# Second half's w1 and w2 as seven block products per chunk, from units prepared during the first half

## What was changed

The second half's `stage1` keeps 3 of its 32 chunks as they were (`DIRECT`). The other 29 go through a new routine `seven`: the chunk's blocks (two blocks of w1, two of w2) and three sums of them meet the four blocks of x (two halves of the features, two groups of tokens) and their sums in seven products of 4 matmuls, and the four results are put together from them. The 29 units are cast and summed during the first half's `hidden`, one in front of every fourth unit of its ring ("e"), stored in DRAM as bf16 (`w12p`, 7 x 512 columns by 128 partitions) and loaded again in the second half. ScalarE copies three products of each chunk out of PSUM, GpSimd does four of the additions between buffers in SBUF, VectorE does four, of which three write PSUM or read it beside SBUF, and the two gates. The sums of x's blocks (`x1_sums`) are made during the direct chunks, two of them in place after the last direct matmul. The diff, cut to its core:

```diff
+DIRECT = 3
+PREPARED = HC - DIRECT
+SEVEN = (J2, J3, J1, J4, J5, J6, J7)
...
+def ring_of(h):
+    r = []
+    for n in range(128):
+        if h == 0 and n % 4 == 2 and 2 <= n // 4 < 2 + PREPARED:
+            r.append(("e", n // 4 - 2 + DIRECT))
+        r.append(("u", n))
+    return r
...
+    w12p = nc.dram_tensor("w12p", [HC, 128, UNIT], BF16).ap()
...
+
+
+            for c in range(DIRECT, HC):
+                k = c - DIRECT
+                g.wait_ge(s_sn2, k + 1)
+                g.wait_ge(s_sn3, k + 1)
+                if k >= 1:
+                    g.wait_ge(s_y, k)
+                g.tensor_tensor(T_22, sm3(k), sm2(k), ALU.subtract).then_inc(s_t, 1)
+                g.wait_ge(s_sn1, k + 1)
+                g.wait_ge(s_t, k + 1)
+                g.tensor_tensor(sm1(k), sm1(k), T_22, ALU.add).then_inc(s_v, 1)
+                g.wait_ge(s_c21, k + 1)
+                g.wait_ge(s_c12, k + 1)
+                g.wait_ge(s_v, k + 1)
+                g.tensor_tensor(T_22, sm2(k), sm3(k), ALU.subtract).then_inc(s_x, 1)
+                g.wait_ge(s_c22, k + 1)
+                g.wait_ge(s_x, k + 1)
+                g.tensor_tensor(sm1(k), sm1(k), T_22, ALU.add).then_inc(s_y, 1)
...
+            def store_prepared(c):
+                r = TURN[0]["e", c]
+                s_.wait_ge(s_ws, r + 1)
+                s_.dma_start(out=w12p[c], in_=wru(0, r, 0, 7)).then_inc(s_sp, 16)
+
+            def load_prepared(c):
+                if c < 2 * DIRECT:
+                    s_.wait_ge(s_m1, 64 + 2 * (c - DIRECT) + 2)
+                else:
+                    s_.wait_ge(s_q7, c - 2 * DIRECT + 1)
+                if c == DIRECT:
+                    s_.wait_ge(s_sp, 16 * PREPARED)
+                s_.dma_start(out=wrp(c, 0, 7), in_=w12p[c]).then_inc(s_wp[c % 3], 16)
 
             def load_xnat(t):
...
+            for n in range(NS, len(STAGED)):
+                if STAGED[n] == (1, "u", 0):
+                    for c in range(DIRECT, HC):
+                        load_prepared(c)
                 load_chunk(n)
+                if STAGED[n - 2][1] == "e":
+                    store_prepared(STAGED[n - 2][2])
...
-                for m in range(64):
+                for m in range((64, 2 * DIRECT)[h]):
...
+            def seven():
+                def product(c, j):
+                    b, f = PRODUCTS[j]
+                    for i in range(4):
+                        mm = t.matmul(sbank(c, j), wrp(c, b)[:, i * 128:(i + 1) * 128],
+                                      x1f(f, i), start=(i == 0), stop=(i == 3))
+                    return mm
+
+
+
+                for c in range(DIRECT, HC):
+                    k = c - DIRECT
+                    t.wait_ge(s_wp[c % 3], 16 * (c // 3))
+                    if k == 0:
+                        t.wait_ge(s_hv, 64 + 3)
+                    elif k >= 2:
+                        t.wait_ge(s_sl1, k - 1)
+                    product(c, J2).then_inc(s_q2, 1)
+                    if k == 0:
+                        t.wait_ge(s_hv, 64 + 4)
+                        t.wait_ge(s_fs, 4)
+                    else:
+                        t.wait_ge(s_sn2, k)
+                    product(c, J3).then_inc(s_q3, 1)
+                    if k >= 1:
+                        t.wait_ge(s_sn3, k)
+                    product(c, J1).then_inc(s_q1, 1)
+                    if k == 0:
+                        t.wait_ge(s_hv, 64 + 5)
+                        t.wait_ge(s_fs, 5)
+                    else:
+                        t.wait_ge(s_sn1, k)
+                    product(c, J4).then_inc(s_q4, 1)
+                    if k >= 1:
+                        t.wait_ge(s_c21, k)
+                    product(c, J5).then_inc(s_q5, 1)
+                    if k == 0:
+                        t.wait_ge(s_hv, 64 + 6)
+                    else:
+                        t.wait_ge(s_c12, k)
+                    product(c, J6).then_inc(s_q6, 1)
+                    if k >= 1:
+                        t.wait_ge(s_hv, 64 + 2 * c - 1)
+                    product(c, J7).then_inc(s_q7, 1)
...
+                s.wait_ge(s_wl[SLOT[n]], 16 * LOADS[n])
+                if r >= 3:
+                    pk, p = RING[h][r - 3]
+                    if pk == "u":
+                        wait_unit(s, h, p)
+                    else:
+                        s.wait_ge(s_sp, 16 * (p - DIRECT + 1))
...
+                s.copy(wru(h, r, 0, 4), wst(n)).then_inc(s_wc, 1)
...
+            def seven():
+                def silu11(c):
+                    k = c - DIRECT
+                    oc = out_chunk(c)
+                    s.wait_ge(s_c11, k + 1)
+                    s.wait_ge(s_hv, 64 + 2 * c)
+                    s.activation(TS[:, 0:512], sbank(c, J7), AF.Silu, bias=0.0,
+                                 scale=SC[:, oc:oc + 1]).then_inc(s_sl1, 1)
+
+                for c in range(DIRECT, HC):
+                    k = c - DIRECT
+                    oc = out_chunk(c)
+                    s.wait_ge(s_q2, k + 1)
+                    s.wait_ge(s_hv, 64 + 2 * c - 2)
+                    s.copy(sm2(k), sbank(c, J2)).then_inc(s_sn2, 1)
+                    s.wait_ge(s_q3, k + 1)
+                    if k >= 2:
+                        s.wait_ge(s_sl2, k - 1)
+                    s.copy(sm3(k), sbank(c, J3)).then_inc(s_sn3, 1)
+                    s.wait_ge(s_q1, k + 1)
+                    s.copy(sm1(k), sbank(c, J1)).then_inc(s_sn1, 1)
+                    if k >= 1:
+                        silu11(c - 1)
+                    if c >= HC - 2:
+                        cast_unit(1, c - HC + 2)
+                    s.wait_ge(s_c12, k + 1)
+                    s.wait_ge(s_hv, 64 + 2 * c - 1)
+                    s.activation(TS[:, 512:1024], sm3(k), AF.Silu, bias=0.0,
+                                 scale=SC[:, oc:oc + 1]).then_inc(s_sl2, 1)
+                silu11(HC - 1)
...
+                        n = 4 * pi + u + 2
+                        if n < 128:
+                            r = TURN[h]["u", n]
+                            if RING[h][r - 1][0] == "e":
+                                cast_unit(h, r - 1)
+                            cast_unit(h, r)
...
+            def x1_sums(f):
+                if f == 0 or f == 3:
+                    v.wait_ge(s_x1tl, 16)
+                    v.wait_ge(s_xzs[1 if f == 0 else 2], 80)
+                elif f == 4:
+                    v.wait_ge(s_xzs[0], 96)
+                else:
+                    v.wait_ge(s_m1, 64 + 2 * DIRECT)
+                for i in range(4):
+                    a, b, op = {0: (-1, -2, ALU.add), 1: (1, -2, ALU.subtract),
+                                2: (2, -1, ALU.subtract), 3: (-1, 1, ALU.add),
+                                4: (2, -2, ALU.add)}[f]
+                    last = total(x1f(f, i), x1f(a, i), x1f(b, i), op)
+                last.then_inc(s_fs, 1)
+
+
...
+            def sums_second(p):
...
+                total(asum_at(u, 0, i), a11, a22, ALU.add)
+                if u < 3:
+                    total(asum_at(u, 1, i), a12, a22, ALU.subtract)
+                    total(asum_at(u, 2, i), a21, a11, ALU.subtract)
+                total(asum_at(u, 3, i), a11, a12, ALU.add)
+                total(asum_at(u, 4, i), a21, a22, ALU.add).then_inc(s_sa, 1)
...
+            def stage1_second():
+                for m in range(2 * DIRECT - 1):
+                    gate(m, 1)
+                    if m == 1:
+                        final_norm(0, 7)
+                    if m >= 2:
+                        x1_sums((0, 3, 4)[m - 2])
+                x1_sums(1)
+                x1_sums(2)
+                gate(2 * DIRECT - 1, 1)
+
+            def seven():
+                def c11(c):
+                    k = c - DIRECT
+                    v.wait_ge(s_q7, k + 1)
+                    v.wait_ge(s_y, k + 1)
+                    total(sbank(c, J7), sm1(k), sbank(c, J7), ALU.add).then_inc(s_c11, 1)
+
+                def gate11(c):
+                    k = c - DIRECT
+                    oc = out_chunk(c)
+                    v.wait_ge(s_sl1, k + 1)
+                    v.wait_ge(s_c21, k + 1)
+                    v.scalar_tensor_tensor(
+                        r0(oc // 16, 0, oc % 16), sm2(k), SC[:, 32 + oc:33 + oc],
+                        TS[:, 0:512], ALU.mult, ALU.mult).then_inc(s_hv, 1)
+
+                for c in range(DIRECT, HC):
+                    k = c - DIRECT
+                    oc = out_chunk(c)
+                    if c == HC - 1:
+                        weight_sums(1, 0)
+                    if k >= 1:
+                        c11(c - 1)
+                    v.wait_ge(s_q4, k + 1)
+                    v.wait_ge(s_t, k + 1)
+                    total(sm2(k), sm2(k), sbank(c, J4), ALU.add).then_inc(s_c21, 1)
+                    if k >= 1:
+                        gate11(c - 1)
+                    v.wait_ge(s_q5, k + 1)
+                    total(sm3(k), sm3(k), sbank(c, J5), ALU.add).then_inc(s_c12, 1)
+                    v.wait_ge(s_q6, k + 1)
```

(166 more changed lines are left out.)

112 lines of the change are left out of this document (60 added, 52 removed).

## The program it belongs to

```python
x = layernorm(x + attn(x))      # linear attention; the energy sums over all 16,384 tokens
x = layernorm(x + ffn(x))
def ffn(x):                     # x: 16384 x 1024, hidden 4096; all weights -1, 0 or 1
    h = silu((x @ w1.T) * s1) * ((x @ w2.T) * s2)     # w1, w2: 4096 x 1024
    h = gelu((h @ h1.T) * sh1)                        # h1, h2: 4096 x 4096
    h = gelu((h @ h2.T) * sh2)
    return (h @ w3.T) * s3                            # w3: 1024 x 4096
```

## The kernel as it stood

| what | value |
|---|---|
| time, three runs | median 2473.52 us (2473.17 to 2579.61) |
| profiled execution | 2472.63 us, span 2471.1 us on its slowest core |
| busy, share of the span | TensorE 96%, VectorE 51%, ScalarE 37%, GpSimd 0% (7 instructions) |
| chain of waits, by engine | TensorE 86%, DMA 7%, VectorE 5% |
| chain of waits, TensorE lines | L462 (h1, h2) 59%, L392 (w1, w2) 17%, L474 (w3) 9% |

### Its profile

The page is one execution under the profiler, slowest core; times in us unless marked ns, Lnnn a source line. Parts: engine busy times, 40 slices in busy tenths (PEclk is TensorE's granted clock), DMA queues, the critical chain, the costliest instruction groups (busy, mean ns, idle before and its releaser), DMA issues.

```text
span 2471.1 us, 31974 instructions; the slowest of 8 cores (2467.3 to 2471.1 us)
## 1 busy us (share of the span) xinstructions
PE 2364.6 (96%) x11678; PEld 1114.9 (45%) x11678; DVE 1250.4 (51%) x2219; ACT 912.3 (37%) x940; POOL 0.7 (0%) x7
## 2 busy tenths in 40 slices
PE   4568999999999999999999999999999999999998
PEld 3554444444444444444444444444444444444443
DVE  3335565545454755454444545445454754545444
ACT  1003442344444444444401222344444444444311
POOL 0000000000000000000000000000000000000000
PEclk8669999999999999999999999999999999999999
DMA  9998776444545454555485444454545454444573
GB/s 319 344 343 265 244 232 197 154 170 171 176 166 187 154 187 160 184 173 182 171 298 179 169 153 152 149 184 158 186 169 182 160 182 173 175 171 171 187 247 119
DMA packets 66185, 478.18 MB, mean 194 GB/s; under 512 B 7344, under 2 KB 7472, under 8 KB 16752
## 3 DMA queue, kind: packets, MB, share of 16 engines
q1 hardware_dynamic: 57392, 441.80, 52.1%
q10 hardware_dynamic: 8640, 34.34, 4.3%
HBM read 457.24 MB, written 18.87 MB: 193 GB/s over the span
## 4 chain that ended last, share of the span: by engine, by line
PE 86%; DMA 7%; DVE 5%; issue 1%; ACT 1%; ACTq 0%; DVEq 0%; SPq 0%
PE P L462 59%; PE P L392 17%; PE P L474 9%; DMA R<-xg 7%; DVE S L899 2%; DVE S L1027 1%; DVE WR L899 1%; ACT WR L669 0%; DVE T L899 0%; PE P L368 0%; PE P L329 0%; DVE R L842 0%; DVE P L899 0%; PE P L544 0%; PE P L353 0%
## 5 line engine op out<-in xcount | busy, mean ns | idle before, releaser
L462 PE MATMUL P<-S,WR 128*128 128x512 bf16 x5120 | 1189.7, 379 | 3.2 <-DVE WR L899 2.1
L899 DVE TENSOR_TENSOR WR<-WR 128x512 bf16<-128x512 bf16 (+1 forms) x1024 | 434.0, 486 | 683.1 <-ACT WR L669 682.8
L462 PEld LDWEIGHTS P<-S,WR 128*128 128x128 bf16 x5120 | 500.4, 98 | 608.9 <-issue 6.7
L669 ACT CAST WR<-WST 128x2048 bf16<-128x2048 f32 x256 | 484.7, 1896 | 519.4 <-PE P L462 287.2
L462 PE MATMUL P<-R,WR 128*128 128x512 bf16 x2048 | 525.6, 379 | 1.1 <-ACT R L704 1.1
L392 PE MATMUL P<-R,WR 128*128 128x512 bf16 x2048 | 446.2, 379 | 2.9 <-DVE WR L793 2.0
L462 PEld LDWEIGHTS P<-R,WR 128*128 128x128 bf16 x2048 | 200.2, 98 | 243.3 <-issue 2.1
L392 PEld LDWEIGHTS P<-R,WR 128*128 128x128 bf16 x2048 | 198.8, 98 | 244.7 <-issue 8.7
L704 ACT ACTIVATE R<-P,SC 128x512 bf16<-128x512 f32 x256 | 169.9, 687 | 299.0 <-DVE P L899 299.0
L474 PE MATMUL P<-S,R 128*128 128x512 bf16 x1024 | 221.3, 379 | 0.0
L684 ACT ACTIVATE T<-P,SC 128x512 f32<-128x512 f32 x128 | 86.9, 687 | 273.7 <-PE P L392 273.6
(11 more groups left out here) (75 smaller groups left out, 497.1 us busy)
## 6 DMA issues: line engine op xcount, KB each, us to landing
WST<-h SPq DMA_DIRECT2D x256, 1024.0 KB, 6.2
WST<-w SPq DMA_DIRECT2D x84, 1024.0 KB, 6.3
R<-xg SPq DMA_DIRECT2D x31, 2048.0 KB, 22.3
WR<-w SPq DMA_DIRECT2D x12, 1024.0 KB, 11.1
R<-x1s ACTq DMA_DIRECT2D x16, 512.0 KB, 5.0
y<-R ACTq DMA_DIRECT2D x15, 512.0 KB, 3.8
S<-xn SPq DMA_DIRECT2D x8, 512.0 KB, 21.8
R<-xn ACTq DMA_DIRECT2D x8, 512.0 KB, 5.8
```

The source lines that it names most:

```text
L462: mm = t.matmul(bank(pi, j), wru(n, b)[:, i * 128:(i + 1) * 128], operand(st, f, 4 * u + i), start=(u == 0 and i == 0), stop=(u == 3 and i ...
L669: s.copy(wru(n, 0, 4), wst(c)).then_inc(s_wc, 1)
L899: return v.tensor_tensor(out, a, b, op)
```

## Expected

The prediction took TensorE to bound the second half's w1 and w2: 2473.5 us, less 25 for removed matmuls, plus 9 for added work and waits, gave 2457.5; it predicted 2457 us, range 2444 to 2486.

## Measured

New time over old: 1.067, so slower.

The kernel became slower: 2640.44 us (median of four executions, 2638.57 the lowest) against 2474.64 us, a ratio of 1.067 (95% interval 1.0645 to 1.0694), so about 166 us more where 17 us less were forecast. The span of the slowest core went from 2471.1 to 2639.0 us. All other lines and stage times are of the slowest core of their run.

What follows compares the result with a forecast made beforehand.

Steps and rivals of the forecast that it cites:

- what is removed: Second half's w1 and w2: 908 instead of 1,024 matmuls, 116 fewer at 0.217 us, take 25 us off the path.
- the 3 us counted for the sums made in place: Second half, start of the seven products: two sums made in place after the last direct matmul add 3 us.
- I count 0 to 3 us: First half's h1 and h2: 29 casts on ScalarE and 29 sums on VectorE, near half idle, add 0 to 3 us.
- the ring's slack: First half's h1 and h2: the third ring slot is lent for a while, which leaves some 2 us of slack.
- four of them (5.6 us) still fit: Second half's seven products: four GpSimd additions a chunk, up to 5.6 us, fit in TensorE's 6.1 us.
- The bound of 1.4 us for an addition: Second half's seven products: one GpSimd addition takes up to 1.4 us, twice VectorE's 0.69 us; no row prices it.
- the sum of 5.1 us for VectorE: Second half's seven products, per chunk: four additions, two gates and, every second chunk, five layer sums take VectorE 5.1 us.
- 1.75 us by the prediction: Second half's seven products: five layer sums on VectorE every second chunk, about 1.75 us, estimated from the weight sums' 1.70 us.
- 4 us at such waits: Second half's seven products: waits among ScalarE, VectorE and GpSimd, whose chain crosses GpSimd four times a chunk, add 4 us.
- The way to the other side: Second half: GpSimd's additions and alternating VectorE operations take 2.1 us each, giving about 2520 us; slower by over 2%: 0.05.
- its 64 us: Second half's seven products: 29 chunks at 8.3 instead of 6.1 us add 64 us, in the case giving about 2520 us.
- the rivals: Whole kernel: outcomes besides within 2% (0.94): slower by over 2%, 0.05, through GpSimd and VectorE; faster by over 2%, 0.01.

## Afterwards

### Why the prediction was wrong

**The measured cause.** The change took 166 us more, where 17 us less were forecast, for two reasons. The larger one, 121.5 us, lies where the units are prepared: the first half's h1 and h2 took 898 us instead of 776.5. An extra unit (its load, cast, sums and store) in 29 of the 32 groups of four weight units made the cast of the group's last unit late. In ScalarE's order that cast stood in front of the copies and Gelus that free the PSUM banks for which TensorE waits. With all loads, casts, sums and stores kept, and just that cast and its sums moved behind the copies and additions of the group, the stage took 804 us and the kernel 2543.95 instead of 2640.44 us. The smaller one, 239 - 176 = 63 us against what the matmuls need, lies in the second half's seven products: beside GpSimd's additions VectorE's operations that read two SBUF buffers took on the mean 1.3 to 2.8 times as long. With these additions cut from 512 to 32 columns the stage took 176 us; that shortens GpSimd's own steps as well, but in the trace of the change 36.5 of the 42 us for which TensorE idled are waits for the gate behind VectorE's layer sums, the operations slowed most. With the cast moved and these additions cut, the kernel was at 1.0021 times the time before (0.9993 to 1.0049).

**Right: what is removed.** The prediction counted 116 matmuls fewer at 0.217 us, 25 us. With GpSimd's additions cut, the direct chunks and the seven products took 21 + 176 = 197 us against 221 us before. Of the 3 us counted for the sums made in place at the start of the seven products TensorE waited 0.9 us.

**Wrong, and the main error: "I count 0 to 3 us" for the first half.** The step was to add up each engine's busy time (ScalarE and VectorE near half idle, DMA at 0.55) and the ring's slack. These shares were right and said nothing about the loss, as the stage wasn't bound by the work of any of these engines but by a loop: casts fill the ring, the loads wait for casts (two staging buffers), the last cast waits for its load, the copies wait for the last cast, and the next group's casts wait for the Gelus. Before, this loop fitted in the 24.2 us that TensorE takes for a group. In one group of the trace of after it was: a cast of 1.9 us, 7.8 us from the issue of the buffer's next load to its cast, 1.9, 7.4 and 1.9 us likewise, and 8.3 us for copies, VectorE's additions and Gelus; 29.2 us in all. The time for which ScalarE's casts waited for h1 and h2's loads was already in the trace of before, between 475 and 1240 us; it more than doubled, while the waits for TensorE, the sign of slack, all but vanished (us in total, times, longest; before, then after between 475 and 1270 us):

```profile
ACT WR L669 <- PE P L462: 144.4, 39, 4.2
ACT WR L669 <- DMA WST<-h: 114.2, 25, 5.7
```

```profile
ACT WR L862 <- DMA WST<-h: 278.8, 79, 7.7
ACT WR L862 <- PE P L646: 14.4, 4, 4.2
```

No single part of the preparation carries the loss: without the extra loads the stage took 844 us, without the stores 820 us, without either 808 us, each in the order of the change. They lengthen the same loop, so their shares don't add up. These are times of the slowest core; over the eight cores the stage took 776.4 us before, 866 to 899 after, 844 to 849 without the extra loads, 811 to 820 without the stores, 803 to 809 without either, and 790 to 804 with the cast moved, so the order of these runs is the same on every core. Of the 27 us that stay when only the cast is moved, the waits of TensorE for weight sums are 15.6 us; what would take the 27 us away wasn't tried.

**Wrong: "four of them (5.6 us) still fit" for GpSimd.** The bound of 1.4 us for an addition held: it took 1.27 us, so four take 5.1 of a chunk's 6.1 us. The Trainium skill (GPSIMD Engine Reference, section 3.1) states a ratio of 1.96 to VectorE for an f32 addition of 2,048 columns. Here, at 512 columns, it was 1.27/0.69 = 1.84. The step that failed was the sum of 5.1 us for VectorE: it took VectorE's durations from stages in which GpSimd was idle. The five layer sums, 1.75 us by the prediction and 1.83 us with GpSimd's additions cut, took 5.80 us beside them, the gate behind the sums came late, and TensorE waited for it. Busy time of VectorE in the stage rose from 139 to 200 us at equal work. The 63 us are 42 us in which TensorE idled and 21 us of longer matmuls, at a granted clock of 0.92 over the stage. The prediction put 4 us at such waits; the term measured 63 us.

**The way to the other side** that was named, GpSimd's additions and VectorE's operations between them three times as long as VectorE's 0.69 us, wasn't the one that came: GpSimd's were 1.84 times as long, and VectorE's four additions of a chunk, all of which read one operand from PSUM (not three of them, as said with the change), kept their 0.68 to 0.69 us. It named the right engine for the smaller loss, by the wrong mechanism; that its 64 us lie beside the 63 us measured is luck. The larger loss wasn't among the rivals at all.

### What to carry to other kernels

Work put into idle shares of in-order engines is priced by the loop it joins, not by the shares: write down for one period which instruction waits for which, with buffers and program order, and compare the sum with the period of the bounding engine. If an instruction that others wait for stands behind one that waits for a transfer, move it first; here that was worth 96 us and changed no work. Before giving GpSimd elementwise work, look which operations of VectorE beside it read two SBUF buffers, and price each of these as if it waited for one GpSimd operation (here such a sum took 1.23 us beside additions of 1.27 us).

### What the runs showed of the hardware

GpSimd's addition of two 128x512 f32 buffers in SBUF took 1.27 us (0.25 us with 32 columns). Beside the full ones, VectorE's bf16 sums of two SBUF buffers took 1227 instead of 431 ns and the gate with two SBUF inputs 1004 instead of 746 ns, while the gate that reads PSUM and one SBUF buffer kept its 745 ns (744). VectorE's additions of one PSUM and one SBUF operand kept their 680 to 687 ns too (684 and 685). The Trainium skill (SBUF — State Buffer, "Who interferes with whom") says that a VectorE instruction with two SBUF inputs contends with a GpSimd instruction that reads SBUF, and that one with at most one SBUF input doesn't, outside VectorE's 2-port performance modes. By that rule the sums and the first gate are slowed and the rest isn't: the trace agrees in all four.

In the seven products, where TensorE idled for 42 of 239 us, the granted clock was 0.92 on the mean, and a matmul's record lasted 376 to 634 ns. Behind a wait of 3.97 us there, TensorE's weight loads started 0.43 us apart for some 5 us, half the pace of 0.217 us, so at the 1.2 and not the 2.4 GHz level. With the idle time gone it was 1.00 and no matmul took more than 379 ns. In the first half's h1 and h2, idle for 92 of 898 us, it was 0.99.

The cores that run the same program differed: in the change's profile h1 and h2 of the first half took 1331.1 - 465.3 = 866 us on core 0 and 899 us on core 3, while before the stage took 776.4 us on every core. Why a loop bound by loads and stores differs so from core to core was not tested.
